# Splitting two more expert weights inside attention, normalising its last rows on ScalarE, and starting the rounding to codes on half columns

### What does this kernel compute?

```python
# sublayer 5: cat = [self attention, cross attention]; codes are fp8 values
xq  = fp8(clip(ln(x) / in_scale, -448, 448).astype(bfloat16))      # for q, k, v and cross q
q   = ln(xq_q @ wq);  k = ln(xq_k @ wk);  v = xq_v @ wv            # 16 query heads, 8 key heads, 128 wide
core = softmax(q k / sqrt(128)) v                                  # the same for the cross part with ctx
x   = layernorm(x + fp8(clip(cat / smooth)) @ wproj * scale)

# sublayer 6: top 2 of 8 experts
weights = softmax(30 * tanh(x @ w_gate / 30)) * mask_of_top_2
for e in range(8):
    out += (silu(x @ w1[e]) * (x @ w3[e])) @ w2[e] * weights[:, e]
x = layernorm(x + out)
```

### What does the change do?

The first column of `round_codes` is scaled in two halves and goes through VectorE's three steps half by half; three products that nobody reads run on TensorE ahead of the first ones. In attention, pieces 5 and 6 of w1 and w3 are split beside w2, in twelve jobs, three in each of the four self pairs, none in the cross pairs; `moe_layer` loads their two parts instead of splitting them. The normalisation of the last rows moves from VectorE to ScalarE (the last row stays on VectorE), GpSimd works out the shift for it earlier in its list, and the stores of the last row move into `gate_layer`. In the last four units the output products come after values and scores, with the filler products (4 and, for two units, 3) spread differently, and 15 instead of 10 at the end.

```diff
-WARM_UNITS, WARM_PRODUCTS, WARM_AT_END, BY_PE = 4, 7, 10, (0, 2, 3, 7)
+WARM_UNITS, WARM_PRODUCTS, WARM_AT_END, BY_PE = 4, (3, 4), 15, (0, 2, 3, 7)
+BY_LOAD = (5, 6)
+WITH_HIGH = tuple(q for q in range(UP_PIECES) if q not in BY_LOAD)
 # round_codes, TensorE
+            for _ in range(3):
+                pe.matmul(ps[7][:, 0:2 * P], ident[:, :], ident[:, :].unsqueeze(1).to_broadcast([P, 2, P]), start=True, stop=True)
             pe.wait_ge(s_signs, 4)
 # round_codes, ScalarE
-                act.activation(y[:, n % 3, :], XT[:, n % CB, :], ACT.Copy,
-                               scale=quant.inv[:, n // CB, n % CB:n % CB + 1]).then_inc(s_y, 1)
+                for h in (halves if n == 0 else [slice(0, TOK)]):
+                    act.activation(y[:, n % 3, h], XT[:, n % CB, h], ACT.Copy,
+                                   scale=quant.inv[:, n // CB, n % CB:n % CB + 1]).then_inc(s_y, 1)
 # round_codes, VectorE (clamp, power and magic are the three steps of before, for one half each)
+            def round_up(n):
+                if n == 0:
+                    for i in range(2):
+                        clamp(n, i)
+                        power(n, i)
+                        magic(n, i)
+                    return
+                for step in (clamp, power, magic):
+                    for i in range(2):
+                        step(n, i)
 # attention
-        def w2_half(u):
-            return slice(0, I) if u.b == 3 else slice(I, 2 * I) if u.b == 13 else None
+        def job(u, steps):
+            k = steps.index(u.b) if u.b in steps else None
+            return None if k is None or u.w >= PAIRS else 3 * u.w + k
+        def half_of_job(u):
+            k, later = job(u, (2, 6, 13)), job(u, (3, 8, 14))
+            return (k, 0) if k is not None else None if later is None else (later, 1)
 # attention, SyncE (jobs are loaded at rows 0, 4, 9 and stored at rows 3, 8, 14 of a pair)
                 def store_rows(u):
-                    if not u.last:
+                    if not u.last or u.b == B - 1:
                         return
 # attention, TensorE
-                in_steps([(queries, 0), (keys_values, 0), (turn_p, 3), (turn_q, 1), (turn_k, 1), (keep_warm, 5), (output, 5), (values, 3),
-                          (scores, 1)])
+                in_steps([(queries, 0), (keys_values, 0), (turn_p_warm, 3), (turn_q, 1), (turn_k, 1), (output, 5), (values, 3),
+                          (scores, 1), (late_output, 5)])
 # attention, ScalarE
+                def row_normed(u):
+                    if u.last and u.b < B - 1:
+                        act.wait_ge(s_shift, u.b + 1)
+                        act.activation(X[:, u.b, :], X[:, u.b, :], ACT.Identity, bias=shift[:, u.b:u.b + 1],
+                                       scale=scale[:, u.b:u.b + 1]).then_inc(s_normed, 1)
-                in_steps([(turned_q, 2), (turned_k, 2), (prepare, 0), (context_high, 0), (scaled, 4), (exps, 2), (turned_p, 3)])
+                in_steps([(turned_q, 2), (turned_k, 2), (prepare, 0), (context_high, 0), (scaled, 4), (row_normed, 8), (exps, 2),
+                          (turned_p, 3)])
+                act.wait_ge(s_normed, B - 1)
 # attention, GpSimd (row_deviation also computes shift = -mean * scale)
-                in_steps([(rounded, 5), (deviation, 0), (prepare, 0), (context_low, 0), (normalise, 2), (row_deviation, 6)])
+                in_steps([(rounded, 5), (row_deviation, 7), (deviation, 0), (prepare, 0), (context_low, 0), (normalise, 2)])
 # attention, VectorE
-                          (magic, 4), (reciprocals, 2), (rounding, 4), (residual, 5), (row_normed, 7), (apply_q, 0)])
+                          (magic, 4), (reciprocals, 2), (rounding, 4), (residual, 5), (apply_q, 0)])
 # gate_layer, SyncE, ahead of the loads
+                for name in ("rows_x", "sums"):
+                    sp.dma_start(io[name][(B - 1) * S:B * S, :], X[:, B - 1, :]).then_inc(experts.stored, 16)
 # moe_layer, SyncE
-                experts.load_up(sp, io, range(UP_PIECES // 2, UP_PIECES))
+                experts.load_up(sp, io, WITH_HIGH[UP_PIECES // 2:])
+                experts.load_split(sp, io)
                 experts.load_w2(sp, io)
 # moe_layer, TensorE, before the tiles
-                pe.wait_ge(experts.s_lo, UP_PIECES - len(BY_PE))
+                pe.wait_ge(experts.s_lo, len(WITH_HIGH) - len(BY_PE))
+                for q in BY_LOAD:
+                    pe.wait_ge(experts.up_loaded[q], 32)
 # moe_layer, ScalarE
-                for q in range(4, UP_PIECES):
+                for q in WITH_HIGH[UP_PIECES // 2:]:
                     experts.split_high(act, q)
 # moe_layer, VectorE
                 experts.split_low(dve, 4)
-                experts.split_low(dve, 5)
-                experts.split_low(dve, 6)
```

More of the change, by code:

```diff
@@ L163, in build @@
         if stop > 3:
-            for name in ("w2_high", "w2_low"):
-                io[name] = nc.dram_tensor(name, (E, P, 2 * I), F32, kind="Internal").ap()
+            for name in ("split_high", "split_low"):
+                io[name] = nc.dram_tensor(name, (E + 2 * PIECE, P, 2 * I), F32, kind="Internal").ap()
         io["centred"] = nc.dram_tensor("centred", (2 * PAIRS, P, PIECES, UW), F32, kind="Internal").ap()
@@ L182, in build @@
                     rows_stored = nc.alloc_semaphore(name="rows_stored")
-                    w2_stored = nc.alloc_semaphore(name="w2_stored")
-                    layer(quant_layer, row_stats, quant, rows_stored, w2_stored)
+                    split_stored = nc.alloc_semaphore(name="split_stored")
+                    layer(quant_layer, row_stats, quant, rows_stored, split_stored)
         args.pop("XT")
         if stop > 5:
-            experts = Experts(ctx, sbuf, nc, rows_stored, w2_stored)
+            experts = Experts(ctx, sbuf, nc, rows_stored, split_stored)
             layer(gate_layer, experts)
@@ L1448, in constants, with quant_layer @@
         return ins
-def quant_layer(row_stats, quant, rows_stored, w2_stored, nc, io, sem, sbuf, **args):
+def quant_layer(row_stats, quant, rows_stored, split_stored, nc, io, sem, sbuf, **args):
     args = dict(nc=nc, io=io, sem=sem, sbuf=sbuf, **args)
@@ L1459, in quant_layer @@
             round_codes(inner, xq, quant, **args)
-        attention(xq, row_stats, quant, rows_stored, w2_stored, **args)
+        attention(xq, row_stats, quant, rows_stored, split_stored, **args)
 def round_codes(ctx, xq, quant, nc, io, sem, sbuf, X, XT, small, ident, ps, col, cols):
@@ L1469, in round_codes @@
     HALF = TOK // 2
+    halves = [slice(h * HALF, (h + 1) * HALF) for h in range(2)]
     y = sbuf(ctx, "y0", [P, 3, TOK], BF16)
@@ L1528, in _, with clamp, power, magic @@
         def _(dve):
[L1529 to L1538, removed]
+            def clamp(n, i):
+                dve.wait_ge(s_y, n + 2 if n else i + 1)
+                h = halves[i]
+                dve.tensor_scalar(y[:, n % 3, h], y[:, n % 3, h], FP8_MAX, -FP8_MAX, ALU.min, ALU.max).then_inc(s_clamp, 1)
+            def power(n, i):
+                dve.wait_ge(s_clamp, 2 * n + i + 1)
+                h = halves[i]
+                dve.tensor_scalar(p2[:, n % 2, h].bitcast(U16), y[:, n % 3, h].bitcast(U16), 0x7F80, None,
+                                  ALU.bitwise_and).then_inc(s_power, 1)
+            def magic(n, i):
                 if n >= 2:
                     dve.wait_ge(s_z, (n - 1) * TILES)
[L1541 to L1544, removed]
+                dve.wait_ge(s_power, 2 * n + i + 1)
+                h = halves[i]
+                dve.tensor_scalar(m[:, n % 2, h], p2[:, n % 2, h], FP8_MIN_NORMAL, ROUND, ALU.max, ALU.mult
+                                  ).then_inc(s_magic, 1)
+            def round_up(n):
[8 more added lines that the diff above has]
+                        step(n, i)
             def copied(n):
@@ L1577, in in_steps, with attention @@
                 stage(Pair(step - lag))
-def attention(xq, row_stats, quant, rows_stored, w2_stored, nc, io, sem, sbuf, X, XT, small, ident, ps, col, cols):
+def attention(xq, row_stats, quant, rows_stored, split_stored, nc, io, sem, sbuf, X, XT, small, ident, ps, col, cols):
     ctx = ExitStack()
@@ L1621, in attention @@
         spread = sbuf(ctx, "row_spread", [P, B], F32)
-        scale = sbuf(ctx, "row_scale", [P, B], F32)
+        scale, fall, shift = (sbuf(ctx, "row_" + n, [P, B], F32) for n in ("scale", "fall", "shift"))
+        s_fall, s_shift, s_last_normed = sem("u_fall"), sem("u_shift"), sem("u_last_normed")
         s_row, s_mean, s_spread, s_scale, s_normed = (sem("u_" + n) for n in ("row", "mean", "spread", "scale", "normed"))
@@ L1638, in context, with source @@
             return b if 0 <= b < B else None
-        def w2_half(u):
-            return slice(0, I) if u.b == 3 else slice(I, 2 * I) if u.b == 13 else None
+        def job(u, steps):
[4 more added lines that the diff above has]
+            return (k, 0) if k is not None else None if later is None else (later, 1)
```

(93 more changed lines are left out.)

### What did one profiled run look like?

The page is one execution under the profiler, slowest core; times in us unless marked ns, Lnnn a source line. Parts: engine busy times, 40 slices in busy tenths (PEclk is TensorE's granted clock), DMA queues, the critical chain, the costliest instruction groups (busy, mean ns, idle before and its releaser), DMA issues. The chain is left out here.

```text
span 1423.1 us, 28274 instructions
## 1 busy us (share of the span) xinstructions
PE 1323.0 (93%) x8453; PEld 1099.1 (77%) x8470; DVE 1083.4 (76%) x2591; ACT 935.4 (66%) x3165; POOL 896.1 (63%) x1063
## 2 busy tenths in 40 slices
PE   9998878895799999999999999999999988999992
PEld 4445566663489999999999998999988865888982
DVE  5898758896788888888998888888888867444443
ACT  3997547775588887888887777777776646233331
POOL 4996237774078687786887767766766732455542
PEclk9999889998999999999999999999999999999996
DMA  9321110000101102001011020020100248577664
GB/s 343 152 119 59 36 46 2 2 2 1 60 2 40 51 1 97 1 31 68 23 64 50 1 90 2 12 79 2 46 1 24 75 169 304 128 165 169 162 161 135
DMA packets 55159, 105.83 MB, mean 74 GB/s; under 512 B 5052, under 2 KB 33668, under 8 KB 52708
## 3 DMA queue, kind: packets, MB, share of 16 engines
q1 hardware_dynamic: 46100, 84.90, 17.3%
q0 software_dynamic: 7488, 10.23, 4.5%
q10 hardware_dynamic: 1424, 8.91, 1.5%
HBM read 75.58 MB, written 28.44 MB: 73 GB/s over the span
## 5 line engine op out<-in xcount | busy, mean ns | idle before, releaser
L1839 ACT ACTIVATE pr_<-ps,neg_ 128x128 f32<-128x128 f32 x512 | 180.9, 365 | 72.7 <-DVE neg_ L1961 72.7
L1856 ACT ACTIVATE y<-ps,invsm 128x128 bf16<-128x128 f32 x512 | 145.9, 368 | 63.1 <-PE ps L1766 62.9
L1902 POOL TENSOR_TENSOR rstd<-var,half 128x6 f32<-128x6 f32 x128 | 172.3, 1346 | 10.2 <-POOL var L1897 0.4
L1913 POOL TENSOR_TENSOR z<-t,m 128x512 fp32r<-128x512 f32 x128 | 148.7, 1162 | 1.7 <-DVE t L1987 1.7
L1897 POOL TENSOR_TENSOR var<-stat,deps 128x6 f32<-128x6 f32 x128 | 25.5, 199 | 194.8 <-DVE stat L1941 194.8
L1748 PEld LDWEIGHTS ps<-qkt 128*128 128x128 f32 x1024 | 134.0, 191 | 10.3 <-ACT qkt L1823 2.7
L1777 PE MATMUL ps<-phi,z 128*128 128x256 f32 x512 | 138.3, 303 | 0.2 <-POOL z L1913 0.2
L1748 PE MATMUL ps<-qkt 128*128 128x128 f32 x1024 | 135.3, 275 | 2.3 <-ACT qkt L1831 2.1
L1906 POOL TENSOR_TENSOR pr_<-pr_,rec_ 128x512 f32<-128x512 f32 x128 | 133.4, 1042 | 3.4 <-DVE rec_ L1968 3.4
L1766 PE MATMUL ps<-XT 128*128 128x256 f32 x512 | 131.7, 379 | 0.9 <-ACT XT L1847 0.8
L1777 PE MATMUL ps<-plo,z 128*128 128x256 f32 x512 | 127.3, 279 | 0.0
(11 more groups left out here) (349 smaller groups left out, 3999.8 us busy)
## 6 DMA issues: line engine op xcount, KB each, us to landing
f_w_low<-w_low SPq DMA_DIRECT2D x39, 512.0 KB
centred<-raw_weights ACTq DMA_DIRECT2D x8, 1024.0 KB, 3.9
w_low<-w_dram SPq DMA_DIRECT2D x8, 1024.0 KB, 10.3
aw_st<-centred SPq DMA_DIRECT2D x7, 1024.0 KB, 6.1
raw_weights<-wself_dram SPq DMA_DIRECT2D x4, 1024.0 KB, 13.7
raw_weights<-wcross_dram SPq DMA_DIRECT2D x4, 1024.0 KB, 14.4
w_rest<-w_dram SPq DMA_DIRECT2D x8, 512.0 KB
w_high<-w_top SPq DMA_DIRECT2D x8, 512.0 KB, 2.7
```

What stands on the lines that cost most here:

```text
L1839: ins = act.activation(pr[:, u.par, h, :], bS[:, h * S:(h + 1) * S], ACT.Exp, bias=neg[:, u.par, h:h + 1], accum_out=tot[:, u.par, h:h + 1])
L1856: ins = act.activation(y[:, u.par, h * S:(h + 1) * S], bO[:, h * S:(h + 1) * S], ACT.Copy, scale=invsm[:, head:head + 1])
L1902: pool.tensor_tensor(rstd[:, u.par, 0:6], v, half[:, :], ALU.pow).then_inc(s_rstd, 1)
L1913: pool.tensor_tensor(z[:, u.par, :], t[:, u.par, :], m[:, u.par, :], ALU.subtract).then_inc(s_z, 1)
```

### What were the times without the change?

| | |
|---|---|
| time, median of three runs | 1425.39 us (1424.55 to 1426.04) |
| the profiled execution: its time, its span | 1424.85 us, 1423.1 us |
| TensorE busy, matmul | 1323.0 us, 93% of the span |
| VectorE, ScalarE, GpSimd busy | 76%, 66%, 63% |
| mean granted clock of TensorE | 0.974 |
| rounding to codes | about 345 to 378 us |
| attention's units | about 378 to 1159 us |
| gate, then routing and splitting | about 1160 to 1169, 1169 to 1205 us |
| tiles of the experts | about 1205 to 1394 us |

### What happened to the run time?

The kernel now needs 0.63% more time.

| | before | changed |
|---|---|---|
| median | 1426.04 us (1424.55 to 1429.27, five runs) | 1435.13 us (1433.29 to 1439.7, five runs) |
| ratio | 1 | 1.0063, 95% interval 1.0044 to 1.0083 |
| span of the profiled execution | 1423.1 us | 1431.7 us |
| mean granted clock of TensorE | 0.974 | 0.974 |

The change made the kernel slower by 0.6%, about 9 us. The two traces differ by 8.5 us (the first scaling starts 0.2 us earlier in the changed one). The table takes the stretches between marks that both traces have: the first scaling of codes (ScalarE), the power of each unit's deviations (GpSimd, once a unit, numbered 0 to 127), the first instruction of the experts' layer (ScalarE) and the last scaled result (VectorE).

What follows compares the result with a forecast made beforehand. The prediction took the kernel as a sequence of stages, each bounded by its own chain. Its terms, 2 + 3 + 2.5 - 0.7 - 1 = about 6 us gained, gave 1419.4 us, range 1415.0 to 1423.2.

Steps and rivals of the forecast that it cites:

- the added splitting: Attention's four self pairs: three jobs each instead of one, GpSimd having room in most, crowded in the fourth; minus 1 us.
- the drain: End of attention: values ahead of outputs and the last store moved into the next block, a gain of about 2.5 us.
- its way to a loss: Full queues: 2 MB more delays gather and first experts' weights by 6 us, ending near 1425 us; chance of slower 0.05.
- rounding to codes: Opening stage: half columns start TensorE's first products earlier, removing VectorE's 1.83 us idle and a little more; about 2 us.
- row normalisation on ScalarE: Last weight pair of attention: VectorE no longer delays query scaling; about nine units, each at most 0.4 us; 3 us.
- the later expert load: After attention's drain: the two moved stores delay the first expert load, costing about 0.7 us.
- the router: Before the experts: VectorE loses two of three last subtractions, but the expert loop starts on a later gather; counted 0.

### Why was the prediction wrong?

A gain of 6 us was forecast, 1419.4 us; the kernel took 1435.13 us, ratio 1.0063 (1.0044 to 1.0083). One term of the sum turned the sign, the added splitting; a second one, the drain, came out with the wrong sign. The loss came by a way that the forecast had not named: its way to a loss was the 2 MB more that the experts load.

**The step that failed: the added splitting at 1 us.** Twelve jobs instead of four in the self pairs (a job loads a weight, splits it in two halves and stores both parts) were priced by GpSimd's free time alone. As a price of the engines' work that was not far off: with eight context buffers instead of four, where nothing waits for a job's load, the stretch from unit 53 to unit 64, most of the fourth self pair, took 65.92 us against 64.14 us before, 1.8 us more. But a job is also a load, a store and the next load into one buffer, all in SyncE's queue, and that path was put at nothing. In the changed kernel the stretch took 77.10 us, 13.0 us more than before.

**The main cause of the slowdown** is that ScalarE sat idle for 10.32 us, once, for a load that SyncE issued late, as SyncE works its list off in order. In the fourth self pair the list also holds context loads, each of which waits until GpSimd has freed one of four buffers. The stores of the job of row 3 stood behind such a load and were issued at 680.14 us, 12.4 us after the data were ready (667.7 us); the next load, which needs the same buffer, followed at 684.62 us; and ScalarE wants it in row 6. The other engines stood with it, and from 684 to 688 us no engine ran anything: 14.67 us passed between two units instead of 6.25 us. TensorE ran nothing from 683.31 to 692.01 us and came back at a granted clock of 0.50, so that the next unit was longer too, 8.48 us against 5.73 us with eight buffers.

Doubling the context buffers, with the engines' work unchanged, took the wait away and brought the kernel to 1424.81 us, ratio 0.9982 (0.9967 to 0.9997). Moving the store ahead of one context load, with four buffers, brought the wait to 5.9 us and the time to 1430.5 us, ratio 1.0039 (1.0026 to 1.0052). Wait and stretch go together: 10.3, 5.9 and 0 us of wait, 77.10, 71.46 and 65.92 us of stretch.

The Trainium skill, "PSUM — Partial Sum Buffer", section "Engine vs sequencer instructions", says that the queue of ScalarE is strict first in, first out. The trace agrees: TensorE had the values that ScalarE scales next done at 678.51 us (677.49 + 1.02), but ScalarE ran nothing from 677.79 us (677.23 + 0.56) to 688.12 us, and scaled them at 688.96 us, behind the split. So a split that nothing needs before the experts held up the whole unit.

**As forecast: rounding to codes, though not wholly by the forecast's step.** About 2 us was forecast from starting VectorE and TensorE on half columns. From the first scaling to GpSimd's power of unit 0 the stretch fell from 34.68 to 32.71 us, 2.0 us, and VectorE's idle 1.83 us after its second column went. But TensorE's granted clock also rose from 0.50 to 1.00 earlier, some 5 instead of some 8 us after the first scaling, behind the three unread products, which the forecast did not price; no run separates them from the half columns. Another 0.6 us, up to the power of unit 1, the forecast had no step for and got by luck: there the first query product found a granted clock of 1.00 (0.50 us) where it had found 0.50 before (0.80 us).

**Right: row normalisation on ScalarE.** 3 us was forecast; the last weight pair fell from 96.14 to 93.32 us, 2.8 us. A unit took 6.28 us instead of 6.59 us, as VectorE no longer held up TensorE's next queries.

**Wrong: the drain.** A gain of 2.5 us from values ahead of outputs and from moving the last store, less 0.7 us for the later expert load, was forecast. From the last unit's deviation to the experts' layer the kernel took 38.97 us instead of 36.38 us, 2.6 us more. Up to the gate layer's first product 0.9 us of that is lost (28.4 against 27.6 us). The forecast saw the filler products in front of the last values, but not that TensorE, too, keeps its order: with values first it waited 1.67 us for ScalarE's copy while output products stood behind, whose input GpSimd had done at 1148.69 us, and the next turn of probabilities came later. With eight buffers, putting the old order back cut this part from 28.5 to 26.7 us. The time as a whole does not tell these two kernels apart, so this is a reading of the traces.

The larger part, 1.7 us, is lost in the gate layer (10.5 against 8.8 us), which ends on ScalarE's split of the first expert piece: it waited 4.02 us for its load instead of 2.29 us. That load is issued 1.29 us after the layer's first product instead of 0.39 us, behind the two stores moved there, 0.9 us later where 0.7 us was forecast; and from its issue to the split 6.6 us pass instead of 5.8 us, for which no run shows the cause. With the old order of TensorE the layer still takes 10.1 us.

**As forecast, as far as the runs can tell: the router.** No gain was forecast, as the gather ends after the subtractions. In the changed kernel, too, a gather stands ahead of the first expert products. The stretch from the experts' layer to the last result fell by 1.6 us; but it lies between 225.9 and 228.4 us in the profiles of the four kernels in which nothing there differs, so that is no finding. The 2 MB more did not delay the first experts: that gather landed 34.6 us after the layer's first instruction, against 34.9 us before.

Without the stall, with eight buffers, the change is worth 2.6 us by the ratio 0.9982 (0.4 to 4.7 us by its interval), and not 6. Its trace, up to the experts' layer, adds up to 2.7 us for the codes, less 1.8 us for the splitting, plus 2.8 us for the row normalisation, less 2.6 us for the drain, 1.1 us in all. The drain, a loss of 2.6 us where 1.8 us were to be won, is 4.4 us of the 4.7 us that are missing from the 5.8 us to which the forecast's terms add up.

### What carries over to other kernels?

When work is moved beside a pipeline, price its transfers too: follow each store and dependent load through the queue that issues it, and ask which waits stand ahead of them there. A row of the issuing engine's timeline that spans tens of microseconds for a few transfers shows an engine that waits between them; it costs nothing until something with a deadline is put behind it. On a queue that runs in order, put an operation that is ready ahead of one that waits. For the stores this brought the ratio to the kernel before from 1.0063 to 1.0039; for the matmuls of the drain the traces show 1.7 us, which the time does not resolve.

### What did the runs show of the hardware?

In the kernel before, the row of SyncE's six context loads in the fourth self pair already spans 56.09 us, as its own timeline shows, and no engine waited for them:

```profile
643.14 56.09 SPq L1678 DMA_DIRECT2D raw_context<-ctxT_dram  x6
```

In the changed kernel two stores of 512 KB each and the next load of 512 KB, through one buffer, took 8 us from the first store's issue (680.14 us) to the load's first use (688.12 us), more than a unit of 5.66 us. The only other transfers issued between 660 and 700 us were three context loads of 128 KB.

TensorE's granted clock was 1.00 while it worked up to 683.31 us; it was 0.50, the lower of its two levels (1.2 of 2.4 GHz), from 688 to 698 us, of which TensorE worked from 692.01 us on. Four value products took 2.08 us there against 1.02 us before the stall, and eight score products 1.91 us against 1.05 us. The stall of one load thus cost more than its own 10.32 us of waiting: the stretch is 11.2 us longer than with eight buffers.
